# Score matmuls of two attention units issued in alternation, in two row groups and two PSUM banks

**Trace summary.** The page is one execution under the profiler, slowest core; times in us unless marked ns, Lnnn a source line. Parts: engine busy times, 40 slices in busy tenths (PEclk is TensorE's granted clock), DMA queues, the critical chain, the costliest instruction groups (busy, mean ns, idle before and its releaser), DMA issues.

```text
span 2882.5 us, 50169 instructions
## 1 busy us (share of the span) xinstructions
PE 2663.6 (92%) x18841; PEld 2461.6 (85%) x18841; DVE 1403.3 (49%) x3664; ACT 1019.5 (35%) x2632; POOL 608.6 (21%) x2270
## 2 busy tenths in 40 slices
PE   0799999989999999999899999999998999999994
PEld 0699899889999998888888899999888888899994
DVE  0244333355445333556555545555555555555548
ACT  0122222245543221333333354554333333355541
POOL 0354311200005233212511100005113411100006
PEclk8788555589998555899899899998999999899996
DMA  2010100111010000000100101110001000011000
GB/s 77 24 35 1 32 1 1 34 39 39 21 39 1 1 1 1 20 1 14 40 1 1 53 20 40 40 39 21 1 1 34 20 1 1 20 39 40 35 6 14
DMA packets 13454, 61.22 MB, mean 21 GB/s; under 512 B 1712, under 2 KB 2992, under 8 KB 12541
## 3 DMA queue, kind: packets, MB, share of 16 engines
q1 hardware_dynamic: 13214, 58.01, 6.2%
HBM read 57.10 MB, written 0.91 MB: 20 GB/s over the span
## 4 chain that ended last, share of the span: by engine, by line
PE 81%; DVE 8%; ACT 4%; issue 2%; POOL 2%; another core or an unknown queue 2%; SPq 0%; DMA 0%; DVEq 0%; ACTq 0%; POOLq 0%
PE ps_score L713 16%; PE ps_proj L583 15%; PE ps_proj L697 14%; PE ps_score L610 9%; PE ps_o L633 7%; PE ps_proj L595 5%; PE ps_proj L656 4%; PE ps_pt L621 4%; PE ps_proj L644 1%; PE ps_score L607 1%; DVE w_lo L1016 1%; ACT hid_hi L801 1%; ACT w_hi L806 1%; PE ps_proj L555 1%
## 5 line engine op out<-in xcount | busy, mean ns | idle before, releaser
L827 POOL TENSOR_TENSOR tmp<-rs 111x1 f32<-111x1 f32 x495 | 110.1, 222 | 2115.8 <-DVE rs L895 2089.9
L713 PE MATMUL ps_score<-w_hi,hid_hi 128*111 128x192 f32 x1848 | 482.7, 261 | 19.0 <-DVE hid_lo L1024 13.7
L800 ACT ACTIVATE hid<-ps_proj 128x336 f32<-128x336 f32 (+1 forms) x672 | 288.6, 429 | 572.3 <-PE ps_proj L697 484.7
L713 PE MATMUL ps_score<-w_hi,hid_lo 128*111 128x192 f32 x1848 | 485.8, 263 | 0.0
L713 PE MATMUL ps_score<-w_lo,hid_hi 128*111 128x192 f32 x1848 | 485.2, 263 | 0.0
L1024 DVE TENSOR_TENSOR hid_lo<-hid,hid_hi 128x336 fp32r<-128x336 f32 (+1 forms) x672 | 323.7, 482 | 321.3 <-ACT hid_hi L801 314.2
L713 PEld LDWEIGHTS ps_score<-w_hi,hid_hi 128*111 128x111 f32 x1848 | 332.1, 180 | 19.9 <-issue 14.0
L583 PE MATMUL ps_proj<-xt,aw_big 96*128 96x111 f32 x2376 | 348.9, 305 | 0.0
L713 PEld LDWEIGHTS ps_score<-w_hi,hid_lo 128*111 128x111 f32 x1848 | 332.9, 180 | 0.0
L713 PEld LDWEIGHTS ps_score<-w_lo,hid_hi 128*111 128x111 f32 x1848 | 331.9, 180 | 0.0
L583 PEld LDWEIGHTS ps_proj<-xt,aw_big 96*128 96x128 f32 x2376 | 323.6, 217 | 8.8 <-issue 1.4
(11 more groups left out here) (155 smaller groups left out, 4430.2 us busy)
## 6 DMA issues: line engine op xcount, KB each, us to landing
w_in<-w_all_dram SPq DMA_DIRECT2D x28, 768.0 KB, 4.3
w_in<-w_all_dram SPq DMA_DIRECT2D x28, 576.0 KB, 5.4
aw_big<-aw_t_dram SPq DMA_DIRECT2D x4, 1728.0 KB, 10.3
patch<-patches_dram SPq DMA_DIRECT2D x11, 333.0 KB, 2.9
wo<-wo_t_dram SPq DMA_DIRECT2D x4, 576.0 KB, 11.8
aw_small<-aw_neigh_dram SPq DMA_DIRECT2D x1, 1309.5 KB
aw_big<-aw_causal_dram SPq DMA_DIRECT2D x1, 864.0 KB, 66.6
aw_small<-aw_diag_dram SPq DMA_DIRECT2D x1, 864.0 KB
```

The source lines that it names most:

```text
L713: last = pe.matmul(bank[0:TG, 0:C], src[:, b % 2, m, at:at + TG], w[:, slot, m, :], start=(m == 0 and i == 0), stop=(m == FC - 1 and i == 2))
L800: act.activation(hid[:, h % 2, 0:n], bank[:, 0:n], func)
```

**Starting point.**

- time before, median of 3: 2899.28 us (2884.97 to 2931.84)
- the profiled execution: 2884.29 us, span 2882.5 us
- TensorE matmuls busy: 2663.6 us, 92%
- TensorE weight loads busy: 2461.6 us, 85%
- VectorE busy: 1403.3 us, 49%
- ScalarE busy: 1019.5 us, 35%
- GpSimd busy: 608.6 us, 21%

**Reference program.**

```python
# attention 0 (neighbour term), 1 (causal), 2 (diagonal left out, scale per head)
attn = jnp.einsum('bhid,bhjd->bhij', q, k) * scale[None, :, None, None]
attn = jnp.where(diag[None, None, :, :], -jnp.inf, attn)
attn = jax.nn.softmax(attn, axis=-1)
out = jnp.einsum('bhij,bhjd->bhid', attn, v)
# attentions 3 to 6 (T5 layers)
scores = jnp.einsum('bqhd,bkhd->bhqk', q, k) + bias
attn = jax.nn.softmax(scores, axis=-1)
ctx = jnp.einsum('bhqk,bkhd->bqhd', attn, v)
```

**Patch.** The program's list has S of units u and u+1 next to each other at even u. TensorE issues both at the even one: it takes both score banks, writes both masks, and alternates the heads of the two units, which lie in different rows. VectorE and ScalarE treat the units one by one as before. The ring of probabilities has four places in place of three. To make room, the scale of the heads is kept with 12 columns and spread when it is used (once, two instructions in place of one).

```diff
         if n < units:
-            steps.append(("S", g, u))
+            if u % 2 == 0:
+                steps += [("S", g, u), ("S", g, u + 1)]
...
+PROB_RING = 4
...
-        hscale = sb("hscale", [KC, QK_SMALL])
+        hscale = sb("hscale", [KC, H])
...
-            prob = sa("prob", [TG, 3, 3, TG])
+            prob = sa("prob", [TG, PROB_RING, 3, TG])
...
                 elif kind == "S":
                     u = step[2]
-                    bank = score_bank(key)
+                    if u % 2:
+                        return
                     if u == 0:
 
                         for what in ("Q", "K", "V"):
                             for j in range(s.items):
                                 proj_out((st, what, g, j))
+                    banks = [score_bank((st, "S", g, u)), score_bank((st, "S", g, u + 1))]
                     if s.pe_mask:
-                        pe.matmul(bank[0:TG, 0:3 * TG], identb[:], maskb[:, a, :, :].rearrange("p h k -> p (h k)"),
-                                  start=True, stop=False, skip_group_check=True)
-                    for i, (c, p) in enumerate(s.heads(u)):
-                        last = pe.matmul(bank[0:TG, i * TG:(i + 1) * TG], qt[p:p + s.rows, par, c, :],
-                                         kt[p:p + s.rows, par, c, :], start=not s.pe_mask, stop=True,
-                                         skip_group_check=True)
-                    last.then_inc(score_full, 1)
+                        for bank in banks:
+                            pe.matmul(bank[0:TG, 0:3 * TG], identb[:], maskb[:, a, :, :].rearrange("p h k -> p (h k)"),
+                                      start=True, stop=False, skip_group_check=True)
+                    last = [None, None]
+                    for i in range(3):
+                        for k, bank in enumerate(banks):
+                            c, p = s.heads(u + k)[i]
+                            last[k] = pe.matmul(bank[0:TG, i * TG:(i + 1) * TG], qt[p:p + s.rows, par, c, :],
+                                                kt[p:p + s.rows, par, c, :], start=not s.pe_mask, stop=True,
+                                                skip_group_check=True)
+                    last[0].then_inc(score_full, 1)
+                    last[1].then_inc(score_full, 1)
...
-                        last = pe.transpose(ps_pt[0:TG, i * TG:(i + 1) * TG], prob[:, n % 3, i, :], ident)
+                        last = pe.transpose(ps_pt[0:TG, i * TG:(i + 1) * TG], prob[:, n % PROB_RING, i, :], ident)
```

More of the change, by code:

```diff
@@ L772, in _ @@
                         act.wait_ge(score_taken[n % 2], n // 2 + 1)
-                    act.activation(prob[:, unit(a, g, u) % 3, :, :], prob[:, unit(a, g, u) % 3, :, :], ACT.Exp).then_inc(prob_ready, 1)
+                    act.activation(prob[:, unit(a, g, u) % PROB_RING, :, :], prob[:, unit(a, g, u) % PROB_RING, :, :], ACT.Exp).then_inc(prob_ready, 1)
                 elif kind == "PT":
@@ L918, in softmax_shift @@
                 scores = bank[0:TG, 0:3 * TG].rearrange("p (h k) -> p h k", h=3)
-                dst = prob[:, unit(a, g, u) % 3, :, :]
+                dst = prob[:, unit(a, g, u) % PROB_RING, :, :]
                 if ATTS[a].t5:
@@ L980, in scale_weights @@
                     w = aw_part(DIAG, 0, QK_SMALL)[0:KC]
-                    ins = dve.tensor_tensor(w, w, hscale[:].unsqueeze(1).to_broadcast([KC, 2, QK_SMALL]), ALU.mult)
+                    for c in range(2):
+                        part = w[:, c, :].rearrange("p (h n) -> p h n", h=H)
+                        ins = dve.tensor_tensor(part, part, hscale[:].unsqueeze(2).to_broadcast([KC, H, 32]), ALU.mult)
+                        if c == 0:
+                            link(ins)
                 tell(ins, aw_scaled, a + 1)
@@ L1196, in lay_out @@
     gw = twice(gw.reshape(C, 3 * E)).reshape(128, 2, 3, E)
-    hs = np.broadcast_to(np.repeat(f["L1_attn_scale"], 32)[None], (KC, QK_SMALL))
+    hs = np.broadcast_to(f["L1_attn_scale"][None], (KC, H))
     rel = np.arange(NTOK)[None, :] - np.arange(NTOK)[:, None]
```

**Predicted.** The prediction took TensorE to bound the attention stages; from 2899 us it subtracted 77 us for overlapping score passes and added 10 us of waits, giving 2832 us, range 2775 to 2893.

**After the run.** Change in run time: +1.4%.

The changed kernel takes 2932.76 us (median of 15 runs) against 2899.28 us before: the ratio is 1.0137, 95% interval 1.0104 to 1.0171. It is slower by 1.4%, by the ratio about 40 us.

The account below looks back on a forecast made before the run.

Parts of the forecast that it names:

- TensorE bounds the attentions, and what the score matmuls give up shortens the end: Attention stages: chain 81% TensorE, score matmuls 9% of it; time they give up shortens the end unless a new wait takes it.
- A pair falls from 1.52 to 1.02 us, weight loads staying serial, 77 us in all: Score steps of two units: streams overlap, weight loads stay serial; 0.50 us saved per pair over 154 pairs, 77 us.
- its other bound, 117 us: Score steps: weight loads run side by side too, so a pair costs one unit; 0.76 us x 154 saved, 117 us.
- Waits give back 10 us, for score banks, in the first three attentions: A pair needs both score banks free, so waits for VectorE on the previous odd unit; 10 us lost, mostly in these attentions.
- the burst on VectorE and V's copies behind it: The pair's 3 us of VectorE work lands in one burst, also ahead of V's copies; part of the 10 us given back.
- The sum: Whole kernel: 2899 - 77 + 10 = 2832 us, with no term for a change of clock.
- The strongest way to the other side (row groups do not overlap, each pair waits for a score bank), 2945 us: Score pairs: no overlap, and each of 154 pairs waits 0.3 us for VectorE; 46 us more, 2945 us.

**Why the prediction was wrong.**

The main cause: putting both score steps of a pair next to each other in the list also put VectorE's second shift ahead of its division of the finished group. Attention-times-V of the next group needs the banks that the division reads, so TensorE stood idle in eight or nine of the eleven groups of every attention but attention 1 (61.9 us in 50 waits in all, 0.6 us before), and after many of these waits the granted clock fell to half. The clock cost more than the waits: attention 0 and the four T5 attentions had 257 us more at half clock, worth about half of that, 129 us. With that one order put back and the alternation kept, the kernel took 2853.85 us, 0.978 [0.966, 0.990] of the kernel before; by the two ratios the order is worth about 105 us. It is not the whole loss: half-clock time in the T5 attentions then fell from 283 to 171 us, not to the 76 us of before, and in attention 0 it rose from 118 to 132 us. With the division made late in the kernel before and nothing else, it took 3310.24 us; its waits were 74 us, its four T5 attentions 425 us longer.

Point by point:

- *TensorE bounds the attentions, and what the score matmuls give up shortens the end.* Right, as long as no wait arises. In attentions 1 and 2, where the clock was at half before and after, the time fell by 49 us; pairs in these two alone gave 2865.73 us, 0.983 [0.970, 0.995].
- *A pair falls from 1.52 to 1.02 us, weight loads staying serial, 77 us in all.* Mis-sized, too small; the prediction had the right case only as its other bound, 117 us. A pair fell to 0.77 us at full clock and from 2.8 to 1.4 us at half: weight loads of two row groups run side by side as well. The page TensorEngine Tiling (Array Packing) of the Trainium skill, Key Properties, says that different tiles can load weights and multiply in parallel. The trace agrees, with twelve passes in 0.77 us. The whole gain, with attentions 1 and 2 at half clock, is about 110 pairs x 0.75 us + 44 pairs x 1.37 us = 143 us.
- *Waits give back 10 us, for score banks, in the first three attentions.* This step failed first. TensorE's idle time in the seven attentions rose from 32 to 106 us, by 74 us, and most of it was a wait that the prediction did not look for: it named the burst on VectorE and V's copies behind it, not the division behind it, which attention-times-V needs at the next step. The score banks were no small matter either: with the division put back, TensorE waited 22.1 us for them in attention 0 alone.
- *The sum took every duration at one clock.* This was the decisive omission. It put a change of the clock at nothing, without a reason. With the terms as measured it is about -143 + 74 + 129 = +60 us; the profiled executions differ by 52.5 us, the medians by 33 us.
- *The strongest way to the other side (row groups do not overlap, each pair waits for a score bank), 2945 us.* Near the time, but not the way: the row groups overlap fully.

In one T5 attention a wait of 2.22 us was followed by 20.5 us at half clock, with TensorE 92% busy over the attention. The page TensorE: Matmul & The Clock Gate of the Trainium skill, section A second HAM failure mode: psum-queue depth-cycling, tells of short idle times between groups of matmuls that make the clock go to and fro. The trace agrees, with six or seven stretches at half clock in each T5 attention of the changed kernel and two in each of the kernel before.

Open: which waits bring the clock down and which do not was not settled; the kernel before has a few of about 1 us in each T5 attention and keeps 0.93 to 0.97. With each pair's passes done once more in attention 0 and the T5 attentions, half-clock time in the T5 attentions fell to 129 us although 53.6 us of waits for the division remained; whether the added work or the shorter single wait (0.51 us after 0.91 us) did that is not shown. Attention 0 stayed slow (233 us) with the division put back; TensorE then waited there for a score bank, and nothing was tried against that wait.

**What to carry to other kernels.**

When a change moves steps in a list that all engines walk, look, for each engine, at what now stands ahead of a result that TensorE needs next, not only at the work that was moved. Here one new wait of 1 to 3 us in nearly every group cost several times its length (74 us of waits, 425 us more time), so read the granted clock by stage, before and after, and price a new wait at more than its length. Small matmuls in different row groups were worth alternating here (with the new list, 2932.76 us alternating and 3043.23 us not), but let the other engines keep their order.

**What the runs showed of the hardware.**

- Passes in two row groups, with two banks as targets, run fully side by side, float32 weight loads included: twelve in 0.77 us where six take 0.76 us, with their weight loads busy 0.66 us in both. In sequence by unit, two units still overlap in part (1.06 us, not 1.52 us).
- The granted clock can be at half with TensorE nearly always busy: attention 1 ran at 0.50 throughout in the kernel before, with 246.96 of 247.80 us busy.
- Waits of 1.3 to 2.7 us for the division, ten in each T5 attention of the kernel before with the division made late, brought these attentions from clocks of 0.93 to 0.97 down to 0.64 to 0.71, and the same 1420 matmul records per attention from about 195 us busy to about 285 us.
- The clock differs from execution to execution: one T5 attention took 200.9 us at 0.97 in the kernel before and 223.9 us at 0.85 in the kernel with pairs in attentions 1 and 2 alone, with the same work in the same order on TensorE. The kernel before itself took 2897.26 us at a mean clock of 0.852 in one execution and 2940.05 us at 0.838 in another.
